# Two-pass adaLN block in fp32 halves: gate and up weights in the held order, first gate block split in the first tile, last tile's order redone

**Profiler page.** One profiled execution on the slowest core, in us unless ns is written; L12 is line 12 of the kernel. 1 busy time (PEld: TensorE's weight loads), 2 busy tenths in 40 slices (PEclk: granted clock), 3 DMA queues, 4 the chain that ended last, 5 costly groups with the idle time before them and its releaser, 6 DMA issues.

```text
span 1398.3 us, 18556 instructions
## 1 busy us (share of the span) xinstructions
PE 1350.7 (97%) x6710; PEld 1103.2 (79%) x6710; DVE 861.4 (62%) x1225; ACT 650.7 (47%) x933; POOL 561.2 (40%) x398
## 2 busy tenths in 40 slices
PE   7899999988889999999999999999999999999998
PEld 5677777766668888888888888788888888888887
DVE  6788888865665555555463655665555555463646
ACT  5577777777553333333333445453333333333411
POOL 1877777743351313323232336561313323232312
PEclk8999999999999999999999999999999999999999
DMA  6322222133411211202020313231211202020102
GB/s 250 122 91 90 90 90 90 60 121 120 143 34 42 68 62 36 82 15 82 15 82 15 112 45 113 76 113 42 72 51 46 82 15 82 15 82 15 67 0 97
DMA packets 91422, 102.43 MB, mean 73 GB/s; under 512 B 68960, under 2 KB 69504, under 8 KB 84864
## 3 DMA queue, kind: packets, MB, share of 16 engines
q1 hardware_dynamic: 91392, 102.05, 22.6%
HBM read 51.69 MB, written 33.57 MB: 61 GB/s over the span
## 4 chain that ended last, share of the span: by engine, by line
PE 79%; DVE 10%; ACT 4%; issue 2%; POOL 2%; DMA 2%; SPq 0%; DVEq 0%; ACTq 0%; POOLq 0%
PE bank L1225 26%; PE bank L1227 25%; PE bank L1226 25%; DVE banks_r L1046 3%; DVE inv_norm L1034 1%; DMA over_x<-xn_bits_scratch 1%; PE bank L1296 1%; ACT up_w_hi L720 1%; POOL up_w_lo L493 1%; DVE ln_raw L868 1%; DVE bank L1004 1%; DVE combT_lo L1015 1%; PE bank L1308 1%; ACT xn L553 1%; DMA x_ring<-in_x_dram 1%
## 5 line engine op out<-in xcount | busy, mean ns | idle before, releaser
L1129 DVE TENSOR_TENSOR h_act<-bank,silu_g 128x512 f32<-128x512 f32 x128 | 88.1, 690 | 407.7 <-PE bank L1227 380.7
L499 POOL TENSOR_TENSOR hs_lo<-h_abs,hs_hi 128x512 fp32r<-128x512 f32 x124 | 170.1, 1401 | 377.7 <-ACT hs_hi L755 377.7
L755 ACT ACTIVATE hs_hi<-h_abs 128x512 fp32r<-128x512 f32 x124 | 72.8, 628 | 325.7 <-DVE h_abs L1170 202.8
L447 POOL TENSOR_TENSOR h_lo<-h_raw,h_hi 128x512 fp32r<-128x512 f32 x64 | 123.2, 1955 | 248.1 <-ACT h_hi L738 248.1
L1225 PE MATMUL bank<-h_hi,up_w_hi 128*128 128x512 f32 x512 | 200.3, 391 | 8.7 <-DVE up_w_lo L1022 6.8
L1225 PE MATMUL bank<-h_hi,gate_w_hi 128*128 128x512 f32 x512 | 201.2, 393 | 4.7 <-POOL h_lo L447 3.1
L1226 PE MATMUL bank<-h_lo,gate_w_hi 128*128 128x512 f32 x512 | 200.2, 391 | 0.0
L1227 PE MATMUL bank<-h_hi,gate_w_lo 128*128 128x512 f32 x512 | 200.0, 391 | 0.0
L1226 PE MATMUL bank<-h_lo,up_w_hi 128*128 128x512 f32 x512 | 199.7, 390 | 0.0
L1227 PE MATMUL bank<-h_hi,up_w_lo 128*128 128x512 f32 x512 | 199.7, 390 | 0.0
L1225 PE MATMUL bank<-down_w_hi,hs_hi 128*128 128x512 f32 x496 | 192.9, 389 | 0.0
(11 more groups left out here) (148 smaller groups left out, 2501.4 us busy)
## 6 DMA issues: line engine op xcount, KB each, us to landing
x_ring<-in_x_dram SPq DMA_DIRECT2D x8, 1024.0 KB, 4.8
x_scratch<-x_ring SPq DMA_DIRECT2D x8, 1024.0 KB, 3.9
xn_bits_scratch<-set_up_stage SPq DMA_DIRECT2D x8, 1024.0 KB, 4.3
over_x<-x_scratch SPq DMA_DIRECT2D x8, 1024.0 KB, 5.0
acc_scratch<-over_x SPq DMA_DIRECT2D x8, 1024.0 KB, 3.9
over_x<-acc_scratch SPq DMA_DIRECT2D x8, 1024.0 KB, 4.9
out_dram<-over_x SPq DMA_DIRECT2D x7, 1024.0 KB, 3.9
w_raw<-in_w_gate_dram SPq DMA_DIRECT2D x4, 1024.0 KB, 5.3
```

The lines of the kernel that those rows point to most:

```text
L447: nc.gpsimd.tensor_tensor(h2_lo[:, k], h2_raw[:, k], h2_hi[:, k].bitcast(F32), ALU.subtract).then_inc(h2_lo_done, 1)
L499: nc.gpsimd.tensor_tensor(hs_lo[:, j], h_abs[:, j], hs_hi[:, j].bitcast(F32), ALU.subtract).then_inc(hs_lo_done, 1)
L755: nc.scalar.activation(hs_hi[:, j], h_abs[:, j], ACT.Copy).then_inc(hs_hi_done, 1)
L1129: nc.vector.tensor_tensor(h_act[:, cc, j], bank[2 * (j % 2) + 1][:], silu_g[:, j % 2], ALU.mult).then_inc(h_done, 1)
```

**Timings so far.**

- time, median of 3 runs: 1401.11 us (1399.98 to 1402.62)
- profiled execution: its time, its span: 1400.13 us, 1398.3 us
- TensorE busy (PE): 1350.7 us, 97% of the span
- VectorE (DVE), ScalarE (ACT), GpSimd (POOL) busy: 861.4, 650.7, 561.2 us
- share of the chain that ended last: PE, DVE, ACT: 79%, 10%, 4%
- mean granted TensorE clock: 0.989

**Reference program.**

```python
mod = (silu(c) @ wmod).reshape(4, 6, 1, 512)          # sa, ca, ga, sb, cb, gb
ga = (2*(ga >= 0) - 1) * maximum(abs(ga), 0.25)       # gb likewise
h = layernorm(x) * (1 + ca) + sa                      # x: 4 x 1024 x 512
x = x + ga * attn(h)     # sigma = elu(h @ Wq.T) + 1; sigma @ memories (4 banks, 16 heads of 32),
                         # each divided by sigma @ memory_norms, banks weighted by a softmax, @ Wo.T
h = layernorm(x) * (1 + cb) + sb
g = silu(h @ w_gate) * (h @ w_up)                     # w_gate, w_up: 512 x 2048
# of each 4 neighbours of g (hidden index 4p .. 4p+3) the 2 largest in magnitude are kept
x = x + gb * (sparsify_2to4(g) @ w_down)
```

**Change tried.** The host hands over the gate and up weights with the columns of each chunk as [j, p], the order in which SBUF holds them; the split reads its source as it lies. The first gate block has a place of its own in SBUF beside the buffers of the first half (`mem_raw` now shares the place of `combined`), is loaded in the set-up, and is split at the end of tile 0; chunk 0's up weights are loaded in the first pass of SP's loop. In the last tile ScalarE joins and splits h2 block by block across the subtiles, makes the up split in subtile 0 and normalizes tile 6 later; GpSimd makes two blocks of `h2_lo` and VectorE two. `h2_hi` now lies over `bitsT_first`. SP loads chunk 1's gate block ahead of the last stores, the bits of tile 1 sooner, and chunk 1's down weights later; ScalarE joins two blocks of tile 1 ahead of the two first SiLUs of chunk 1.

```diff
         mods = ctx.enter_context(nc.sbuf_tensor("mods", [P, 4, K, B], F32))
+        gate_w, up_w, down_w = [None] * SLOTS, [None] * SLOTS, [None] * SLOTS
+        gate_w[0] = [ctx.enter_context(nc.sbuf_tensor(f"gate_w0_{half}", [P, K, J, P], F32R)) for half in ("hi", "lo")]
...
             ga_all = sba("ga_all", [P, B, D])
-            mem_raw = sba("mem_raw", [P, K, NB, DH])
+            mem_raw = combined[:].rearrange("p k (n e) -> p k n e", n=NB)
...
-        gate_w, up_w, down_w = [None] * SLOTS, [None] * SLOTS, [None] * SLOTS
-        gate_w[0] = in_halves("gate_w0", [P, K, J, P])
         up_w[0] = in_halves("up_w0", [P, K, J, P])
+        gate_w[1] = in_halves("gate_w1", [P, K, J, P])
         h2_raw = sbb("h2_raw", [P, K, T])
-        h2_hi = sbb("h2_hi", [P, K, T], F32R)
         with ExitStack() as first_tile:
             bitsT_first = first_tile.enter_context(nc.sbuf_tensor("bitsT_first", [P, K, 2, T], U16))
+        h2_hi = sbb("h2_hi", [P, K, T], F32R)
         h2_lo = sbb("h2_lo", [P, K, T], F32R)
...
         bitsT = over_x1_rest[:, 1:3].bitcast(U16).rearrange("p k (h n) -> p k h n", h=2)
-        gate_w[1] = in_halves("gate_w1", [P, K, J, P])
         up_w[1] = in_halves("up_w1", [P, K, J, P])
...
             if m < 2:
-                raw = raw.rearrange("q k (p j) -> q k j p", j=J)
+                raw = raw.rearrange("q k (j p) -> q k j p", j=J)
             return hi, lo, raw
...
                 sp.dma_start(norm_raw[:], norm_hd.rearrange("(k p) n -> p k n", p=P)).then_inc(norm_in, 16)
-                sp.dma_start(mem_raw[:], mem_hd.rearrange("(k p) n e -> p k n e", p=P)).then_inc(norm_in, 16)
+                sp.dma_start(mem_raw, mem_hd.rearrange("(k p) n e -> p k n e", p=P)).then_inc(norm_in, 16)
                 load_mod(GA, x_ring[:, place(2)])
...
             load_mod(CB, set_up_stage[:])
+            sp.dma_start(w_stage(0, 0), w_dram(0, 0)).then_inc(w_in[RANK[0, 0]], 16)
...
-                    sp.wait_ge(sigma_done, 4 * NT)
-                    sp.wait_ge(x1_out, 16 * (t - 1))
+                    sp.wait_ge(h1_lo_done, 4 * NT)
                     sp.dma_start(bitsT_first[:].rearrange("p k h n -> p (k h) n"), bits_dram[0],
...
                 if t == 1:
-                    load_w((0, 0))
-                if t == NT - 1:
                     sp.wait_ge(w_lo_dve, 1)
...
-
+                if t == NT - 1:
                     sp.wait_ge(xn2_done, 4 * t)
...
                     load_w((1, 1))
+                    sp.wait_ge(w_lo_dve, 2)
+                    load_w((1, 0))
                 store_bits(t - 1)
-            sp.wait_ge(w_lo_dve, 2)
-            load_w((1, 0))
             store_x1(NT - 1)
+            sp.wait_ge(xn2_done, 4 * NT)
+            sp.wait_ge(x1_out, 16 * NT)
+            load_bits(1, 0)
             store_bits(NT - 1)
...
             load_w((0, 2))
-            sp.wait_ge(w_lo_pool, 1)
-            load_w((1, 2))
             sp.wait_ge(w_lo_dve, 4)
-            sp.wait_ge(x1_out, 16 * NT)
-            load_bits(1, 0)
...
             load_bits(1, 1)
+            sp.wait_ge(w_lo_pool, 1)
+            load_w((1, 2))
             sp.wait_ge(bits_joined, 8)
...
-            def h2_low(t2):
-                for k in range(K):
+            def h2_low(t2, blocks=range(K)):
+                for k in blocks:
                     pool.wait_ge(h2_hi_done, 4 * t2 + k + 1)
...
                                             ALU.add).then_inc(comb_done, 1)
-                    if last and s == 1:
-                        h2_low(0)
+                    if last and s < 2:
+                        h2_low(0, (s,))
                     if not last and s in (1, 2):
...
                             h1_split(t + 1, before_last=transposed, part=None if first else 1)
-                        if not first:
+                        if not first and not last:
                             normalize(t - 1, 1, xn2, xn2_done)
                     if s == 3:
-                        if not first:
+                        if not first and not last:
                             split_bits(t - 1, (0, 1))
                         transposed()
+                        if last:
+                            split_bits(t - 1, (0, 1))
                     if last and s == 0:
+                        for k in (0, 1):
+                            join_h2(0, 0, k)
+                            h2_high(0, (k,))
+                        split_w(SPLITS[1])
+                    if last and s in (1, 2):
+                        join_h2(0, 0, s + 1)
+                        h2_high(0, (s + 1,))
+                    if last and s == 2:
+                        normalize(t - 1, 1, xn2, xn2_done)
+                    if first and s == 3:
                         split_w(SPLITS[0])
-                        join_h2(0, 0, 0)
-                        join_h2(0, 0, 1)
-                    if last and s == 1:
-                        join_h2(0, 0, 2)
-                        join_h2(0, 0, 3)
-                        h2_high(0)
-                    if last and s == 2:
-                        split_w(SPLITS[1])
...
-            def h2_high(t2):
-                act.wait_ge(h2_done, 4 * t2 + 4)
-                for k in range(K):
+            def h2_high(t2, blocks=range(K)):
+                for k in blocks:
+                    act.wait_ge(h2_done, 4 * t2 + k + 1)
                     nc.scalar.activation(h2_hi[:, k], h2_raw[:, k], ACT.Copy).then_inc(h2_hi_done, 1)
...
             normalize(last_tile, 1, xn2, xn2_done)
-            act.wait_ge(x1_done, 4 * NT)
             split_w(SPLITS[2])
...
             split_bits(last_tile, (2, 3))
+            act.wait_ge(x1_done, 4 * NT)
             split_w(SPLITS[3])
...
             split_w(SPLITS[4])
+            join_h2(1, 1, 0)
+            join_h2(1, 1, 1)
             silu(1, 0)
...
             hs_high(0, first=True)
-            item(1, 1, {j: lambda j=j: join_h2(1, 1, j) for j in range(J)}, started=2)
+            item(1, 1, {0: lambda: join_h2(1, 1, 2), 1: lambda: join_h2(1, 1, 3)}, started=2)
             act.wait_ge(up_done, 8)
...
                     dve.wait_ge(bn2_done, 4 * t)
-                if last:
-                    split_w_low(SPLITS[0])
-
...
                 scale_banks(u + 3, 1, first)
+                if last:
+                    dve.wait_ge(h2_lo_done, 2)
+                    for k in (2, 3):
+                        dve.wait_ge(h2_hi_done, k + 1)
+                        nc.vector.tensor_tensor(h2_lo[:, k], h2_raw[:, k], h2_hi[:, k].bitcast(F32),
+                                                ALU.subtract).then_inc(h2_lo_done, 1)
                 late_stats(t, 0, u)
...
                     nc.vector.tensor_scalar(mods[:, 3], mm2[:, 1], 1.0, None, ALU.add).then_inc(mods_ready, 1)
+                    split_w_low(SPLITS[0])
...
         "norm_hd": norm.transpose(1, 2, 0).reshape(h * dh, nb),
-        "w_gate": a["L0_ffn_w_gate"],
-        "w_up": a["L0_ffn_w_up"],
+        "w_gate": a["L0_ffn_w_gate"].reshape(d, -1, P, J).transpose(0, 1, 3, 2).reshape(d, -1),
+        "w_up": a["L0_ffn_w_up"].reshape(d, -1, P, J).transpose(0, 1, 3, 2).reshape(d, -1),
         "w_down": a["L0_ffn_w_down"],
```

**After the run.** Faster: a run takes 1.7% less time than it did.

| | before | after |
|---|---|---|
| median | 1401.29 us (1399.98 to 1402.62, 4 runs) | 1378.14 us (1377.34 to 1378.78, 4 runs) |
| ratio | | 0.9834, 95% interval 0.9817 to 0.9851 |
| span of the profiled execution | 1398.3 us | 1375.5 us |
| PE, DVE, ACT, POOL busy | 1350.7, 861.4, 650.7, 561.2 us | 1343.9, 854.5, 635.3, 556.0 us |
| mean granted TensorE clock | 0.989 | 0.993 |

The kernel is 23.15 us faster (1.7%), where 20 were forecast, inside the range.

The account below looks back on a forecast made before the run. TensorE was taken to bound both halves, other engines setting the pace only where they meet. Gains of 23 us, less 4 and 1, plus 2, gave 20 net: 1381 us, range 1374 to 1390, faster at 0.95.

Parts of the forecast that it names:

- What the layout does: Gate and up splits, no longer strided: ScalarE's 3.94 us to fall towards 1.90, VectorE's 3.84 to 2.4.
- 6 had been forecast from loads and splits that come sooner: Where the halves meet: of TensorE's 6.8 us wait for up_w_lo some 6 go.
- VectorE's gate split leaves the last tile, about 7 us: Last tile: the 3.5 us wait for banks_r and most of the 3.9 us for combT_lo go.
- The bits of tile 1, "another 5 of idle time": Tile 1, after the last tile: its bits, joined sooner, save another 5 us of idle time.
- Full clock gives back 4 to 5 us: Where the halves meet: of an estimated 6 us lost to the clock over 140 us, 4 to 5 return.
- The new wait for the first SiLU of chunk 1, charged at 4 us: ScalarE holds that SiLU behind the down split, which waits for a store and a load, and two joins: 4 us lost.
- Tile 0, charged at 1 us: Tile 0 gets 1.9 us more work on ScalarE and 2.4 on VectorE; charged at 1 us.
- The second half, 2 us: Middle of the second half: the four gate and up splits there give back 2 us.
- the two wins (23.8 for 23): Where the halves meet: gains from waits, clock and tile 1's bits sum to about 23 us, of at most about 27.

**Why the prediction was right, and where its terms were off.**

**Main cause.** The change has two parts, the layout of the weights and the new order of work, and each gains about half, nearly all of it where the kernel's two halves meet; by the medians they hardly overlap. With the weights' layout alone the kernel gained 10.6 us, with the new order and the gate block's own place alone 12.2, with both 23.15. TensorE's products are the same; its idle time in 280 to 420 us fell from 20.9 to 6.1 us and the granted clock of 310 to 320 us rose from 0.69 to 1.00. Before, VectorE, ScalarE and GpSimd kept it waiting there 6.8 us for low parts of up weights, 3.9 for combT_lo (the low part that its products with Wo need), 3.5 for banks_r (the scaled banks) and 3.1 for h2's low part. In steps: the layout gave 10.6 us, the gate split moved to tile 0 on top of it 2.1; joins in one stretch again cost the finished kernel 4.9, and the later load and joins of tile 1's bits 4.7. That is 22.3 of the 23.15.

**What the layout does (held).** The forecast put ScalarE's strided split at half its time and VectorE's at 2.4 us. They went from 3.9 to 1.90 us and from 3.8 to 2.29. The Trainium skill, page "SBUF — State Buffer", note on cachelines in the section on Door 1, says that consecutive accesses within one 16-byte line run at full rate and that each crossing to a new line costs; here every fp32 element of the source lay four elements on, in a new line, and by that rule the trace agrees: a split that steps through the lines took 2.0 times as long on ScalarE and 1.7 times on VectorE. With the layout alone the 6.8 us wait for the up weights went, of which 6 had been forecast from loads and splits that come sooner; with the old layout under the new order, loads included, it was 7.0, so the shorter splits are what removes it.

**"VectorE's gate split leaves the last tile, about 7 us" (wrong as the only cause).** The time was won, but not by that alone. Moving the split to tile 0 on top of the layout brought the time only 2.1 us down: the wait for banks_r went, and TensorE then waited 4.5 us for combT_lo, behind a stretch of joins and high parts on ScalarE from 306.6 to 313.0 us. Spreading those joins and high parts over the subtiles, with two of h2's low parts moved to VectorE, is worth 4.9 us: with all that undone in the finished kernel, the wait was 4.3 us again. The forecast named the joins, but gave them no term of their own, so that the 7 us came out is in part luck: the change happened to hold what the term left out. All in all the first gate product started 10.2 us sooner, clock included. No run spreads the joins with the split left in the last tile, so it stays open whether the split had to move.

**The bits of tile 1, "another 5 of idle time" (right in size, made up differently).** With their load and joins put back the finished kernel was 4.7 us slower, with a 4.0 us wait for h2's low part and a clock of 0.83 around it. In the comparison of before and after, TensorE gained 3.3 us in front of tile 1's first gate block and 3.4 us in it, because the block runs at full clock; only the first of these is idle time.

**"Full clock gives back 4 to 5 us" (held).** An estimate by slices of 10 us, TensorE's busy time times the missing share of the clock, gives 6.3 us lost in 280 to 420 us before (6 had been estimated) and 1.4 after.

**The new wait for the first SiLU of chunk 1, charged at 4 us (right in place, wrong in worth).** The forecast saw that SiLU held up behind the down split and two joins. It came so: 1.9 us idle at the third gate block of chunk 1, which then took 4.31 us (355.56 to 359.87) instead of 2.72, with the clock at 0.84 in 350 to 360 us; the lead fell from 17.1 to 13.3 us. But with that SiLU put ahead of the down split the kernel took 1377.21 us, a ratio to before of 0.9834 like that of the finished kernel, and its trace is 0.9 us ahead of it in tile 1. That trace gained 3.3 us in chunk 1 and gave 2.4 back in tile 1: 0.6 in the first gate block, where TensorE now waited for h2's low part, and 1.8 at the next wait for a SiLU, which grew from 1.0 to 2.8 us, because VectorE's masks and ScalarE's high parts ahead of it came only 0.9 us sooner. So the charge should have been about 1 us at most: most of that wait was time that a slower chain on VectorE and ScalarE would have taken back anyway. Of the two things put ahead of the SiLU it was the joins that made the wait: with tile 1's bits and joins as before and the down split still ahead of it, the wait was gone.

**Tile 0, charged at 1 us (none seen, but 1 us could not be).** The last tile's first transposes start at 300.34 us before and 300.28 after, with ScalarE's 1.92 us and VectorE's 3.14 us for the gate split now in tile 0. But over all traces that place lies at 298.8 to 302.1 us with the split in tile 0 (six kernels) and at 300.3 and 301.0 without it, so a cost of 1 us would not stand out. The near tie is partly chance: after was 1.1 us ahead at 93 us and lost it in one 1.65 us wait at 166 us that none of the other traces has.

**The second half, 2 us (2.6).** The one wait for up_w_lo from GpSimd, 1.96 us at 895 us, is gone, and by the layout: under the new order with the old layout it was still there. The lead of after stood at 20.2 us in front of it, 22.3 behind it, 22.8 another 11 us on, and 22.8 at the end.

```profile
895.01 0.50 PE L1225 MATMUL bank<-h_hi,up_w_hi 128*128 128x512 f32 x1 [1.96 <-POOL up_w_lo L493]
```

**The sum.** Forecast 23 - 4 - 1 + 2 = 20. By the starts of TensorE's blocks it is 17.1 won up to chunk 1's second gate block, 3.8 given back to the SiLU's wait, 6.7 won at tile 1, 0.1 after it and 2.7 from there to the end: 22.8. The 2.8 us beyond the forecast are 1.0 for tile 0 (as these two traces have it), 0.8 on the two wins (23.8 for 23), 0.7 from tile 1 to the end, and 0.3 of the rest. The 3.8 of the SiLU's wait close to the charge of 4 don't confirm that charge: without the wait only 0.9 more would have come by the trace, and nothing by the medians.

**What to carry to other kernels.**

Where one engine waits for several others in turn, taking the named releaser away uncovers the next one that is nearly as late: here the split named behind the 3.5 us wait was worth 2.1 us alone, and the joins on another engine had to move too. Price a wait, old or new, by how late the next chain is and not by its own length. Lay data out on the host in the order in which the chip holds it when a copy would else step through it: that was 10.6 us for three lines.

**What the runs showed of the hardware.**

VectorE's mask steps depend on what GpSimd does at the time. In the finished kernel, the same pair_lo step and the same comparison took:

```profile
347.60 1.22 DVE L1161 TENSOR_TENSOR pair_lo<-h_abs 128x1024 f32<-128x1024 f32 x1
...
350.47 0.68 DVE L1165 TENSOR_TENSOR both_of<-pair_lo,pair_hi 128x512 bf16<-128x512 f32 x1
```

```profile
371.78 2.32 DVE L1161 TENSOR_TENSOR pair_lo<-h_abs 128x1024 f32<-128x1024 f32 x1
...
377.96 1.77 DVE L1165 TENSOR_TENSOR both_of<-pair_lo,pair_hi 128x512 bf16<-128x512 f32 x1
```

In the first pair GpSimd was idle (0.00 us busy in 340 to 350 us) or had just begun, in the second it was busy for 13.80 of 15 us. Each step grew by about 1.1 us, near the 1.3 us of one 128x512 operation of GpSimd. The hidden activation, which reads one operand from PSUM, did not grow: with the first SiLU of chunk 1 put ahead of the down split it took 0.68 us while GpSimd was making the down weights' low part (349.47 to 355.7 us), and 0.68 us at 343.62 us, before GpSimd began. The Trainium skill, page "SBUF — State Buffer", section "SBUF: two separate sides", says that GpSimd and a VectorE instruction with two SBUF inputs take turns at one pair of ports, for the whole instruction; the trace agrees. It is what turned an earlier SiLU into slower masks.

A short wait of TensorE can cost as much again in clock, but its length doesn't tell whether it will. In the finished kernel 1.9 us of waiting was followed by a block of 4.31 us instead of 2.72, at a granted clock of 0.67; before the change the 3.1 us wait in front of tile 1 was followed by one of 6.1 us (395.65 to 401.78), at 0.50, and the 5.4 us wait at 360.80 us by one of only 4.4 us. The first line below is of after, the second of before:

```profile
355.00:360.00 5.00, 4.45 (x13) 3.52 (x14) 4.36 (x9) 1.55 (x4) 1.03 (x1) 0.67 0.96 264
```

```profile
395.00:400.00 5.00, 4.27 (x8) 2.50 (x9) 4.93 (x4) 2.14 (x2) 5.00 (x4) 0.50 0.19 42
```

But with that SiLU put ahead of the down split a 2.8 us wait, at 388.78 us, was followed by a block of 2.85 us at full clock, and so was one of 2.8 us with the new order alone. The row of the former:

```profile
380.00:400.00 20.00, 17.23 (x76) 13.96 (x75) 9.49 (x11) 10.35 (x15) 9.12 (x6) 1.00 0.14 27
```

TensorE had been busy for over 10 us, but for waits of at most 0.3 us, ahead of both the 1.9 us wait and this one. What decides between them stays open here.
